# q and k kept on chip: scores of four heads on quarters of the array, one softmax in rows of queries

## The chip, the cores and the metric

The kernel runs on all 8 cores of one Trainium2 chip, each with its own program and data and without exchange between them. The metric is the device time in microseconds of the slowest core. A core has five engines that run their queues in order and wait for each other through semaphores: TensorE (PE, with its weight loads listed as PEld), VectorE (DVE), ScalarE (ACT), GpSimd (POOL) and SyncE (SP), which here issues every DMA.

## The reference

One decoder layer with normalisation behind each block. Input x is 4 x 512 x 512; a batch is shared by two cores, each of which computes 256 of the 512 rows.

```python
# causal attention, H = 16 heads of DH = 32
q, k, v = split(x @ w_qkv)
scores = einsum('bqhd,bkhd->bhqk', q, k) / sqrt(DH)
attn = softmax(where(causal, scores, -inf))
x = layernorm(x + einsum('bhqk,bkhd->bqhd', attn, v).reshape(b, t, d) @ w_o)
# cross attention: x as logits over the 512 context rows
attention = softmax(einsum('bnd,bmd->bnm', ctx @ Wq.T + bq, ctx @ Wk.T + bk))
x = layernorm(x + einsum('bln,bmn->blm', x, attention))
# BitNet FFN: ternary weights, activations in 8 bits, a Walsh-Hadamard transform before the last product
intermediate = silu(bitlinear(x, w_gate)) * bitlinear(x, w_up)          # 512 -> 2048
x = layernorm(x + h_bitlinear(intermediate, w_down))                    # 2048 -> 512
```

## The kernel before

**Order.** `layer_steps` (the function is printed below) returns one list of items by hand. Every engine walks this list and does its own part of each item, in that order, so the list is the order of all four queues. An item names a PSUM bank; `full[bank]` and `emptied[bank]` count its producers and readers, and PE waits with the next item of a bank until the bank is emptied. The eight banks are W0, W1, M0, M1, S0, S1, O0, O1. SP has its own order, written out in its block.

**Tiles.** A core has two slots s = 0, 1 of 128 query rows. Slot 0 sees 256 keys, slot 1 all 512, in key tiles `pos` 0 to 3; masks (bf16, added by a matmul with the identity) hide what is not causal. The 16 heads are four groups g of four heads j (HG = 4). q, k, v and the scores are computed at high accuracy from halves: `lower` makes lo = value - hi, and three terms lo x hi, hi x lo, hi x hi are added (`three_terms`, lines 842 to 844).

**Attention.** `k` and `q` project a group (128 features, four heads of 32 rows). `k_out` and `q_out` write hi (ACT, L544) and lo (DVE, L633) to `stage`. SP stores both to HBM (`store_stage`) and loads them again (`load_stacks`, L423) with one head's 32 rows stacked three times over partitions 0 to 95 as hi, hi, lo beside hi, lo, hi, so one matmul of 96 rows gives the three terms. Then, for each group:

- `ms`: scores with queries in partitions (L903), a mask (L905), and DVE's negated row maximum (L692). Six banks' worth.
- `mt`: the maxima turned by PE (L912) and copied by ACT into rows 96 to 99 of the stack (L563), where constant rows written by POOL select them.
- `st`: the scores again with keys in partitions, now with the maximum already subtracted (L923), a mask (L925), and ACT's exponential into `probs` (L576). A pass u covers two key tiles; `PASSES` lists them.
- `od`: products with v and with a block of ones, four heads on quarters of the columns (L941), so that o and its denominators lie in one bank; `o`: DVE's reciprocal (L702) and product (L706).

**Around it.** `energy`, `e_norm`, `aT` are the softmax of the cross attention. `abs` (ACT, L535) sums |w| over a quarter (128 x 2048) of gate, up or down (k = 0, 1, 2); `total` and `scale` form the scale, `tern` (DVE, L723 and L724) rounds a quarter to ternary bf16. A gate item needs tern (0,*), an up item tern (1,*). Quarters 0 and 1 of down are loaded after tern (0,*), quarters 2 and 3 after tern (1,*), into the memory that these free (L463). After attention: `wo` (L953), `add`, `x1T`, `xm` (L963), `xadd` (from L743), `x_quant`, `x2qT`, `x_factors`, then gate and up (L982), h1, t2, h2, yT and down.

## Time and profile before

| | us |
|---|---|
| median of 3 runs | 183.69 (183.67 to 186.02) |
| the profiled execution | 186.05 |
| its slowest core, span from first to last instruction | 184.3 |
| busy: PE, DVE, ACT, POOL | 148.2, 117.1, 91.3, 16.2 |
| DMA | 28.85 MB |

Busy times of an engine are read against the span; PE's are longer than what it needs, since matmuls overlap and their ends are modelled: what a matmul costs in a row of them is the distance from one start to the next. Seven other cores run at the same time, with spans from 176.3 to 183.7 us. Start times in the rows are counted from the first instruction of the slowest core.

### The profile page before, as it was taken

The page shows a single profiled execution, that of the slowest core. Times are in us where ns is not written, and L with a number is a line of the kernel's source. Part 1 is how long each engine was busy: PE and PEld are TensorE (multiplying, and loading weights), DVE is VectorE, ACT ScalarE, POOL GpSimd, SP SyncE. Part 2 cuts the span into 40 slices and gives each one's busy share as a digit, 9 for nine tenths or more (in the row PEclk, how much of TensorE's full clock was granted, in tenths as well). Part 3 has the DMA queues.
Part 4 walks back from the last instruction along what each step waited for, and adds up shares of the span by engine and source line. Part 5 has one row for each costly group of instructions (what it writes and reads, how often), then busy time and mean ns, then how long its engine had stood idle before and what let it go on. Part 6 is the DMA issues. An engine that isn't in the chain of part 4 may idle for free.

```text
span 184.3 us, 3386 instructions; the slowest of 8 cores (176.3 to 184.3 us)
## 1 busy us (share of the span) xinstructions
PE 148.2 (80%) x1334; PEld 117.4 (64%) x1334; DVE 117.1 (64%) x219; ACT 91.3 (50%) x149; POOL 16.2 (9%) x27
## 2 busy tenths in 40 slices
PE   7497758982999898119998798889998999977970
PEld 7375536861777766016766646565688999967760
DVE  0233729550476296005999669996777788899981
ACT  3235428556039955402869414456754435775420
POOL 4003279000000000000000000020010000000011
PEclk9999999997599999955899999999999999999996
DMA  6889985899999999999993650083000000000002
GB/s 124 130 218 383 226 285 190 213 227 297 384 196 228 277 229 192 180 223 215 366 310 117 224 235 0 0 327 132 4 0 4 0 5 0 0 4 0 0 19 98
DMA packets 9134, 28.85 MB, mean 157 GB/s; under 512 B 1280, under 2 KB 2560, under 8 KB 7424
## 3 DMA queue, kind: packets, MB, share of 16 engines
q1 hardware_dynamic: 9120, 28.64, 56.0%
q8 instruction: 11, 0.18, 0.4%
q14 instruction: 3, 0.02, 0.1%
HBM read 24.58 MB, written 3.67 MB: 153 GB/s over the span
## 4 chain that ended last, share of the span: by engine, by line
PE 37%; DMA 22%; DVE 22%; SPq 8%; ACT 5%; issue 4%; POOLq 0%; POOL 0%; DVEq 0%
DMA stack<-staged_halves 10%; DMA w_raw<-w_qkv 7%; PE bank L982 6%; DVE rounded L723 5%; DMA staged_halves<-stage 5%; PE bank L1014 4%; PE bank L903 4%; PE bank L953 4%; SPq L393 3%; PE bank L989 3%; PE bank L999 2%; PE bank L905 2%; PE bank L842 2%; PE bank L963 2%; SPq L394 2%
## 5 line engine op out<-in xcount | busy, mean ns | idle before, releaser
L692 DVE TENSOR_REDUCE neg_max<-bank 128x1 f32<-128x512 f32 (+1 forms) x24 | 16.1, 689 | 21.4 <-PE bank L905 20.9
L903 PE MATMUL bank<-stack 96*128 96x256 f32 (+1 forms) x32 | 14.7, 501 | 12.5 <-DMA stack<-staged_halves 12.4
L903 PEld LDWEIGHTS bank<-stack 96*128 96x128 f32 x32 | 8.1, 253 | 14.0 <-issue 13.1
L923 PE MATMUL bank<-stack 128*128 128x256 f32 x64 | 16.1, 349 | 0.5 <-ACT probs_b L576 0.3
L842 PE MATMUL bank<-xT_lo,wqkv_hi 128*128 128x512 f32 (+1 forms) x32 | 12.7, 397 | 3.9 <-DVE wqkv_lo L633 3.9
L576 ACT ACTIVATE probs_a<-bank 128x512 f32<-128x512 f32 x16 | 9.1, 599 | 13.5 <-PE bank L925 13.3
L923 PEld LDWEIGHTS bank<-stack 128*128 128x128 f32 x64 | 10.8, 201 | 4.2 <-issue 2.7
L633 DVE TENSOR_TENSOR wqkv_lo<-w_raw,wqkv_hi 128x1024 fp32r<-128x1024 f32 (+1 forms) x5 | 5.8, 1162 | 11.3 <-ACT wqkv_hi L519 9.5
L576 ACT ACTIVATE probs_b<-bank 128x256 f32<-128x256 f32 x16 | 5.8, 383 | 13.2 <-PE bank L925 13.2
L843 PE MATMUL bank<-xT_hi,wqkv_lo 128*128 128x512 f32 (+1 forms) x32 | 11.4, 356 | 0.0
L844 PE MATMUL bank<-xT_hi,wqkv_hi 128*128 128x512 f32 (+1 forms) x32 | 11.2, 352 | 0.0
L905 PE MATMUL bank<-masks,ident_b 128*128 128x256 bf16 x32 | 10.9, 346 | 0.0
L842 PE MATMUL bank<-wqkv_lo,xT_hi 128*128 128x512 f32 x16 | 7.4, 465 | 3.8 <-DVE wqkv_lo L633 2.6
L842 PEld LDWEIGHTS bank<-xT_lo,wqkv_hi 128*128 128x128 f32 x32 | 6.7, 211 | 5.1 <-DVE wqkv_lo L633 4.5
L497 POOL TENSOR_TENSOR rstd<-moments,row_eps 128x1 f32<-128x1 f32 x2 | 0.6, 293 | 102.7 <-DVE moments L637 102.7
L925 PE MATMUL bank<-masks,ident_b 128*128 128x256 bf16 x32 | 9.4, 292 | 0.0
L600 ACT ACTIVATE gated<-scaled 128x512 f32<-128x512 f32 x8 | 5.0, 629 | 8.6 <-DVE scaled L779 8.6
L544 ACT CAST stage<-bank 128x512 fp32r<-128x512 f32 (+1 forms) x8 | 3.6, 485 | 11.0 <-PE bank L844 10.8
L999 PE MATMUL bank<-hadamards,y1T 128*128 128x128 f32 x64 | 8.5, 281 | 0.4 <-ACT y1T L610 0.4
L535 ACT ACTIVATE absolute<-up_raw 128x2048 bf16<-128x2048 f32 x4 | 7.6, 1907 | 2.4 <-DMA up_raw<-up 2.4
L989 PE MATMUL bank<-hadamards,inner 128*128 128x128 f32 x64 | 8.7, 279 | 0.0
L982 PE MATMUL bank<-x2qT,up_t 128*128 128x128 bf16 x128 | 8.4, 219 | 0.0
(155 smaller groups left out, 380.1 us busy)
## 6 DMA issues: line engine op xcount, KB each, us to landing
gate_raw<-gate SPq DMA_DIRECT2D x4, 1024.0 KB, 11.5
up_raw<-up SPq DMA_DIRECT2D x4, 1024.0 KB, 14.4
down_raw<-down SPq DMA_DIRECT2D x4, 1024.0 KB, 8.1
staged_halves<-stage SPq DMA_DIRECT2D x8, 384.0 KB, 6.0
w_raw<-w_qkv SPq DMA_DIRECT2D x4, 512.0 KB, 11.4
stack<-staged_halves SPq DMA_DIRECT2D x8, 256.0 KB, 8.2
stack<-staged_halves SPq DMA_DIRECT2D x4, 384.0 KB, 6.7
x_raw<-x_T SPq DMA_DIRECT2D x4, 256.0 KB, 10.2
```

Of the source, the lines that this page charges most:

```text
L576: act.activation(out, scores, ACT.Exp, scale=SCALE).then_inc(emptied[bank], 1)
L692: dve.tensor_reduce(out, value, AX_X, ALU.max, negate=True).then_inc(emptied[bank], 1)
L842: pe.matmul(out, lhs[0], rhs[1], start=start, stop=False)
L843: pe.matmul(out, lhs[1], rhs[0], start=False, stop=False)
L844: return pe.matmul(out, lhs[0], rhs[0], start=False, stop=stop)
L903: pe.matmul(out[:, i * n:(i + 1) * n], stack[g][0:96, h, s * P:(s + 1) * P], stack[g][0:96, h, Q:Q + n], start=i == 0, stop=False)
L905: ins = pe.matmul(out[:, (i + 1) * n - 2 * P:(i + 1) * n], ident_b[:], masks[:, s, :], start=False, stop=i == len(heads) - 1)
L923: pe.matmul(out[:, i * Q:(i + 1) * Q], stack[g][:, j, Q + pos * P:Q + (pos + 1) * P], stack[g][:, j, 0:Q], start=i == 0, stop=False)
L925: ins = pe.matmul(out[:, :].rearrange("p (i t) -> p i t", i=2)[:, :, u * P:(u + 1) * P], ident_b[:], masks[:, 2 + u, :].rearrange("p (i t) ...
L982: ins = pe.matmul(out[:, j * P:(j + 1) * P], weight[:, c, (4 * n + j) * P:(4 * n + j + 1) * P], x2qT[:, s, c * P:(c + 1) * P], start=c == ...
L989: ins = pe.matmul(out[:, j * P:(j + 1) * P], inner[:, n, j * P:(j + 1) * P], h128, start=True, stop=True)
L999: ins = pe.matmul(out[:, j * P:(j + 1) * P], y1T[:, n % 2, j * P:(j + 1) * P], h16, start=True, stop=True)
```

## The change

The exchange with HBM goes. `k_out` and `q_out` write hi and lo to `qk`, which keeps all four groups (q scaled by 1/sqrt(DH)). `ms` takes the three terms for four heads as twelve matmuls of 32 rows, head j on rows 32j of the array and in bank `QUAD[j]`, then adds four masks. DVE takes the maximum of each bank, and ACT takes the exponential from the same scores, with the row sum as its accumulated output, so `mt`, `st` and the constant rows go. PE turns the exponentials 128 x 128 at a time (`pt`), DVE (slot 0) or ACT (slot 1) copies them to `probsT`. `od` multiplies with v, and at the end with the inverse sums as stationary operand against the identity, which spreads them over rows; ACT copies that part, DVE multiplies. The list of items up to the first gate items is written anew, with k, q, od, aT, wo, x1T, xm and total on a ring of O0 and O1, and memory is laid out anew. SP issues the loads of gate and up with no exchange between them. `rounded` has one buffer for two. Later FFN items keep their order.

```diff
-PASSES = ((0, 0), (0, 1), (1, 0), (2, 0), (3, 0), (2, 1), (1, 1), (3, 1))
-STACK_OF = (0, 1, 2, 0)
+QUAD = (W0, W1, M0, M1)
...
+    def ms(g, s):
+        return [i for j in range(HG) for i in item("ms", g, s, j, bank=QUAD[j])]
...
+    def pt(g, s, n):
+        return item("pt", g, s, n, ring=s_ring)
...
-    do(xproj[0], xproj[1], ("abs", 0, 0), k[1], q[1], ("k_out", 1), ("q_out", 1), energy[0], energy[1], ("abs", 0, 1))
...
-    do(od[3, 0], od[3, 1][:1], ("o", 3, 0), wo[0][:3], st(2, 1, 0), ("tern", 1, 0), wo[0][3:], st(2, 1, 1), ("add", 0))
-    do(st(2, 1, 2), ("tern", 1, 1), item("x1T", 0, bank=M1), st(2, 1, 3), od[2, 1][1:], st(1, 1, 0), st(1, 1, 1))
-    do(item("xm", 0, bank=M0), ("tern", 1, 2), ("tern", 1, 3), ("o", 2, 1), ("abs", 2, 0), st(1, 1, 2), st(1, 1, 3), ("xadd", 0), od[1, 1][1:], st(3, 1, 0), ("x_quant", 0), st(3, 1, 1), wo[1][0:1], st(3, 1, 2))
...
+    turns[s_ring] = turns[o_ring] = 1
+    do(item("k", 1, bank=W0), item("q", 1, bank=W1), item("xproj", 0, ring=s_ring), ("k_out", 1), item("xproj", 1, ring=s_ring), ("q_out", 1))
+    do(ms(0, 0), ("abs", 0, 0), item("energy", 0, ring=s_ring), one("k", 2), item("energy", 1, ring=s_ring), ("e_norm", 0), ("sums_inv", 0, 0))
+    do(one("q", 2), ("k_out", 2), ("e_norm", 1), item("energy", 2, ring=s_ring), ("q_out", 2), item("energy", 3, ring=s_ring))
+    do(ms(0, 1), pt(0, 0, 0), pt(0, 0, 1), ("e_norm", 2), ("e_norm", 3), ("abs", 0, 1), one("k", 3), one("q", 3), ("k_out", 3), ("q_out", 3))
+    do(("sums_inv", 0, 1), one("od", 0, 0), ms(1, 0), ("o", 0, 0), pt(0, 1, 0), pt(0, 1, 1), ("abs", 0, 2), pt(0, 1, 2), pt(0, 1, 3), ("sums_inv", 1, 0), ms(2, 0))
+    do(one("od", 0, 1), pt(1, 0, 0), pt(1, 0, 1), ("abs", 0, 3), ("o", 0, 1), one("aT", 0), ("sums_inv", 2, 0), ms(3, 0), one("od", 1, 0), pt(2, 0, 0), pt(2, 0, 1), ("o", 1, 0))
+    do(one("total", 0), ("scale", 0), ("sums_inv", 3, 0), one("od", 2, 0), ms(1, 1), pt(3, 0, 0), pt(3, 0, 1), ("o", 2, 0), ("abs", 1, 0), ("tern", 0, 0), one("od", 3, 0))
+    do(one("aT", 1), ("sums_inv", 1, 1), ("o", 3, 0), ("tern", 0, 1), one("aT", 2), one("aT", 3))
+    do(pt(1, 1, 0), pt(1, 1, 1), ms(2, 1), ("abs", 1, 1), pt(1, 1, 2), pt(1, 1, 3), ("tern", 0, 2), one("wo", 0, parts=NG))
+    do(one("od", 1, 1), ("add", 0), ("sums_inv", 2, 1), ("o", 1, 1), pt(2, 1, 0), pt(2, 1, 1), ms(3, 1), ("abs", 1, 2), ("tern", 0, 3), one("x1T", 0), pt(2, 1, 2), pt(2, 1, 3))
+    do(one("od", 2, 1), one("xm", 0), ("o", 2, 1), ("abs", 1, 3), ("xadd", 0), ("sums_inv", 3, 1), one("total", 1), ("scale", 1), ("tern", 1, 0), pt(3, 1, 0), pt(3, 1, 1), pt(3, 1, 2), pt(3, 1, 3))
+    do(("x_quant", 0), ("tern", 1, 1), one("od", 3, 1), item("x2qT", 0, ring=s_ring), ("silu_table",), ("x_factors", 0), ("o", 3, 1), ("tern", 1, 2), one("wo", 1, parts=NG), ("abs", 2, 0), ("tern", 1, 3), ("add", 1))
+    do(item("factor", 0, ring=s_ring), one("x1T", 1), ("abs", 2, 1))
...
-    do(g[0, 0], wo[1][2:], ("add", 1), item("factor", 0, ring=s_ring), ("scaled", 0, 0), g[0, 1], item("x1T", 1, bank=O1), ("silu", 0, 0), ("abs", 2, 2), up[0, 0])
-    do(("scaled", 0, 1), ("silu", 0, 1), item("xm", 1, bank=O0), ("inner", 0, 0), ("abs", 2, 3), up[0, 1], h1(0, 0), ("xadd", 1), g[0, 2], up[0, 2])
+    do(g[0, 0], ("scaled", 0, 0), g[0, 1], ("silu", 0, 0), ("abs", 2, 2), up[0, 0])
+    do(("scaled", 0, 1), ("silu", 0, 1), one("xm", 1), ("inner", 0, 0), ("abs", 2, 3), up[0, 1], h1(0, 0), ("xadd", 1), g[0, 2], up[0, 2])
...
-    stage = mem.at("stage", mem.STAGE, [P, 2, 2, Q + T], F32R)
...
+    qk = [mem.at(f"qk_{h}", mem.QK + 12 * i, [P, NG, Q + T], F32R) for i, h in enumerate(("hi", "lo"))]
+    exps = [mem.at("exps0", mem.EXPS + 8, [P, HG, Q], F32), mem.at("exps1", mem.EXPS, [P, HG, T], F32)]
+    probsT = [mem.at("probsT0", mem.TURNED + 8, [P, HG, Q], F32), mem.at("probsT1", mem.TURNED, [P, HG, T], F32)]
...
-    rounded = [mem.at(f"rounded{i}", at + 4, [P, 2048], I16) for i, at in enumerate((mem.CTX, mem.X_T))]
...
+    rounded = mem.at("rounded", mem.CTX + 4, [P, 2048], I16)
...
-            load_weights(0, 0)
-            store_stage(0)
...
-            load_weights(0, 3)
-            load_stacks(1)
...
+            load_weights(0, 0, 1, 2, 3)
+            sp.wait_ge(v_first_ready, 1)
+            sp.wait_ge(v_split_ready, KD - 1)
+            sp.wait_ge(split_ready, 2 * KD)
+            load_weights(1, 0, 1, 2)
+            sp.wait_ge(consts_ready, N_CONSTS)
             wait_full(sp, ("xproj", 0))
             wait_full(sp, ("xproj", 1))
-            store_stage(2)
-            load_weights(1, 0)
-            store_stage(3)
-            load_weights(1, 1)
+            load_weights(1, 3)
...
-            load_stacks(2)
-            load_stacks(3)
             sp.dma_start(wo_raw[:], io["w_o"]).then_inc(wo_loaded, 16)
-            load_weights(1, 2, 3)
...
-                pool.memset(stacks[n][96:128, :, 0:Q].bitcast(F32), 0.0).then_inc(stack_cleared, 1)
...
+                if kind == "ms":
+                    g, s, j = name[1:]
+                    act.wait_ge(max_ready, maxes.after(name))
+                    if g > 0:
+                        wait_full(act, ("pt", g - 1, s, j if s else j // 2))
+                    act.activation(exps[s][:, j, :], src[:, 0:Q if s == 0 else T], ACT.Exp, bias=neg_max[:, g, s, j:j + 1],
+                                   accum_out=sums_of[:, g, s, j:j + 1]).then_inc(emptied[bank], 1)
+                if kind == "od":
+                    g, s = name[1:]
+                    wait_full(act, name)
+                    if g > 0:
+                        wait_emptied(act, ("od", g - 1, s))
+                    act.copy(o_inv[:, s * P:(s + 1) * P], src[:, P:2 * P]).then_inc(inv_copied, 1)
+                if kind == "pt" and name[2] == 1:
+                    g, s, j = name[1:]
+                    wait_full(act, name)
+                    if g > 0:
+                        wait_full(act, ("od", g - 1, s))
+                    act.copy(probsT[1][:, j, :], src[:, :]).then_inc(emptied[bank], 1)
...
+                    if kind == "k_out":
...
+                        dve.wait_ge(hi_ready, halves.after(name))
+                        dve.scalar_tensor_tensor(out=qk[1][:, g, 0:Q], in0=ps[at][:, 0:Q], scalar=SCALE, in1=qk[0][:, g, 0:Q],
+                                                 op0=ALU.mult, op1=ALU.subtract).then_inc(emptied[at], 1)
...
+                    dve.tensor_reduce(neg_max[:, g, s, j:j + 1], src[:, 0:Q if s == 0 else T], AX_X, ALU.max,
+                                      negate=True).then_inc(max_ready, 1)
+                if kind == "sums_inv":
+                    g, s = name[1:]
+                    wait_emptied(dve, *[("ms", g, s, j) for j in range(HG)])
+                    dve.reciprocal(sums_inv[:, g, s, :], sums_of[:, g, s, :]).then_inc(inverted, 1)
+                if kind == "pt" and name[2] == 0:
+                    g, s, n = name[1:]
+                    wait_full(dve, name)
+                    if g > 0:
+                        wait_full(dve, ("od", g - 1, s))
+                    dve.tensor_copy(probsT[0][:, 2 * n:2 * n + 2, :].rearrange("p j t -> p (j t)"),
...
-                    wait_full(dve, ("od", g, s))
+                    dve.wait_ge(inv_copied, outs.after(("od", g, s)))
                     at = bank_of[("od", g, s)]
                     cols = slice(s * P, (s + 1) * P)
-                    link(dve.reciprocal(o_recip[:, cols], ps[at][:, P:2 * P]))
...
-                    dve.tensor_tensor(oT[:, g, cols], ps[at][:, 0:P], o_recip[:, cols], ALU.mult).then_inc(emptied[at], 1)
+                    dve.tensor_tensor(oT[:, g, cols], ps[at][:, 0:P], o_inv[:, cols], ALU.mult).then_inc(emptied[at], 1)
...
+                if kind == "ms" and name[3] == 0:
+                    g, s = name[1:3]
...
+                    quad = [("ms", g, s, j) for j in range(HG)]
+                    for other in quad[1:]:
+                        if banks[bank_of[other]].after(other) > 1:
+                            pe.wait_ge(emptied[bank_of[other]], banks[bank_of[other]].after(other) - 1)
+                    wait_emptied(pe, ("k", g), ("q", g))
+                    pe.wait_ge(consts_ready, N_CONSTS)
+                    for left, right in ((0, 1), (1, 0), (0, 0)):
+                        for j in range(HG):
+                            rows = slice(DH * j, DH * (j + 1))
+                            pe.matmul(ps[QUAD[j]][:, 0:n], qk[left][rows, g, s * P:(s + 1) * P], qk[right][rows, g, Q:Q + n],
+                                      start=(left, right) == (0, 1), stop=False)
+                    for j in range(HG):
+                        pe.matmul(ps[QUAD[j]][:, n - 2 * P:n], ident_b[:], masks[:, s, :], start=False,
+                                  stop=True).then_inc(full[QUAD[j]], 1)
+                if kind == "pt":
+                    g, s, n = name[1:]
+                    heads = (n,) if s else (2 * n, 2 * n + 1)
+                    wait_emptied(pe, *[("ms", g, s, j) for j in heads])
+                    for i, j in enumerate(heads):
+                        for pos in range(2 * s + 2):
+                            at = (2 * i + pos) * P
+                            ins = pe.transpose(out[:, at:at + P], exps[s][:, j, pos * P:(pos + 1) * P], ident[:])
                 if kind == "od":
...
+                    if g == 0 and s == 0:
+                        wait_emptied(pe, *[("v", t) for t in range(TT)])
+                    wait_emptied(pe, *[("pt", g, s, n) for n in range(2 * s + 2)])
+                    for pos in range(2 * s + 2):
+                        for j in range(HG):
+                            head = HG * g + j
+                            pe.matmul(out[DH * j:DH * (j + 1), 0:P], v_sb[:, pos, head * DH:(head + 1) * DH],
+                                      probsT[s][:, j, pos * P:(pos + 1) * P], start=pos == 0, stop=False)
+                    pe.wait_ge(inverted, inverses.after((g, s)))
+                    for j in range(HG):
+                        ins = pe.matmul(out[DH * j:DH * (j + 1), P:2 * P], sums_inv[:, g, s, j:j + 1].to_broadcast([P, DH]),
+                                        ident[:], start=False, stop=True)
```

## Rows read from the trace of the kernel before

**Rows 1.** The page's part 4: chain that ended last, shares of the span by line.

```profile
DMA stack<-staged_halves 10%; DMA w_raw<-w_qkv 7%; PE bank L982 6%; DVE rounded L723 5%; DMA staged_halves<-stage 5%; PE bank L1014 4%; PE bank L903 4%; PE bank L953 4%; SPq L393 3%; PE bank L989 3%; PE bank L999 2%; PE bank L905 2%; PE bank L842 2%; PE bank L963 2%; SPq L394 2%
```

**Rows 2.** Table of stretches: attention, busy us of each engine, then granted clock, DMA share, GB/s.

```profile
40.80:125.80 85.00, 66.90 (x662) 47.68 (x663) 54.39 (x94) 43.71 (x73) 0.95 (x2) 0.90 0.80 225
```

**Rows 3.** Timeline of PE: the two waits for stacks (start, us, instruction, idle before).

```profile
45.11 0.55 PE L903 MATMUL bank<-stack 96*128 96x256 f32 x1 [4.33 <-DMA stack<-staged_halves]
...
82.28 0.55 PE L903 MATMUL bank<-stack 96*128 96x256 f32 x1 [8.05 <-DMA stack<-staged_halves]
```

**Rows 4.** Granted clock: the page's slices of 4.6 us, then two stretches of 1 us.

```profile
PEclk9999999997599999955899999999999999999996
...
44.00:45.00 1.00, 0.00 (x0) 0.00 (x0) 0.00 (x0) 0.23 (x2) 0.00 (x0) 0.60 0.85 295
...
78.00:79.00 1.00, 0.00 (x0) 0.00 (x0) 0.00 (x0) 0.00 (x0) 0.00 (x0) 0.67 1.16 245
```

**Rows 5.** Timeline of PE: projections in fp32r, then a mask, scores, a mask.

```profile
35.08 0.39 PE L842 MATMUL bank<-xT_lo,wqkv_hi 128*128 128x512 f32 x1
...
37.80 0.28 PE L842 MATMUL bank<-xT_lo,wqkv_hi 128*128 128x256 f32 x1
...
39.23 0.40 PE L842 MATMUL bank<-xqk_lo,xqk_hi 128*128 128x512 f32 x1
...
63.57 0.28 PE L905 MATMUL bank<-masks,ident_b 128*128 128x256 bf16 x1
...
63.81 0.28 PE L905 MATMUL bank<-masks,ident_b 128*128 128x256 bf16 x1
```

**Rows 6.** Timeline of PE: column-tiled products of od (0,1).

```profile
64.03 0.42 PE L941 MATMUL bank<-probs_a,v_sb 128*32 128x128 f32 x8
64.27 0.40 PE L941 MATMUL bank<-probs_a,ones 128*32 128x128 f32 x8
64.49 0.40 PE L941 MATMUL bank<-probs_a,v_sb 128*32 128x128 f32 x8
```

**Rows 7.** Groups of instructions by line, the removed ones of DVE and ACT.

```profile
L692 DVE TENSOR_REDUCE neg_max<-bank 128x1 f32<-128x512 f32 (+1 forms) x24 | 16.1, 689 | 21.4 <-PE bank L905 20.9
...
L576 ACT ACTIVATE probs_a<-bank 128x512 f32<-128x512 f32 x16 | 9.1, 599 | 13.5 <-PE bank L925 13.3
...
L702 DVE RECIPROCAL o_recip<-bank 128x128 f32<-128x128 f32 x8 | 7.6, 954 | 0.5 <-PE bank L941 0.3
...
L576 ACT ACTIVATE probs_b<-bank 128x256 f32<-128x256 f32 x16 | 5.8, 383 | 13.2 <-PE bank L925 13.2
...
L563 ACT CAST stack<-bank 4x1024 fp32r<-4x1024 f32 x4 | 4.0, 1010 | 1.9 <-PE bank L912 1.8
```

**Rows 8.** Timeline of PE's weight loads: transposes of aT.

```profile
71.98 1.29 PEld L893 LDWEIGHTS bank<-ident,e_sb 128*128 128x128 f32 x12 [0.22 <-issue]
```

**Rows 9.** Timeline of ACT: an exponential with its sum, an abs, two exponentials without.

```profile
41.57 0.68 ACT L551 ACTIVATE e_sb<-bank,x_neg_max 128x512 f32<-128x512 f32 x1
...
42.24 1.90 ACT L535 ACTIVATE absolute<-gate_raw 128x2048 bf16<-128x2048 f32 x1
...
101.12 1.09 ACT L576 ACTIVATE probs_a<-bank 128x512 f32<-128x512 f32 x2
```

**Rows 10.** Timeline of DVE: ternary steps of up, then xadd 0.

```profile
113.80 1.28 DVE L723 TENSOR_SCALAR rounded<-up_raw,w_scale 128x2048 int16<-128x2048 f32 x1
...
115.85 1.29 DVE L723 TENSOR_SCALAR rounded<-up_raw,w_scale 128x2048 int16<-128x2048 f32 x1
...
119.10 0.68 DVE L743 TENSOR_TENSOR x<-bank,x_own 128x512 f32<-128x512 f32 x1
```

**Rows 11.** Timeline of PE: xm 1.

```profile
130.94 3.66 PE L963 MATMUL bank<-aT,x1T 128*128 128x512 f32 x8
```

**Rows 12.** The page's part 6, DMA issues: down weights (count, KB, us to landing).

```profile
down_raw<-down SPq DMA_DIRECT2D x4, 1024.0 KB, 8.1
```

**Rows 13.** Table of stretches of 1 us after the last matmul.

```profile
180.00:181.00 1.00, 0.00 (x0) 0.00 (x0) 0.07 (x2) 0.00 (x0) 0.74 (x2) 0.86 0.16 59
```

225 lines of the change are left out of this document (43 added, 182 removed).

## Prediction

> **What bounds the kernel now.** I read the chain that ended last first, because it names what releases what. It holds two DMA entries that belong to the exchange of the q and k halves with HBM: 10% of the span on loading the stacks and 5% on storing the staged halves, more than any line of an engine has [rows 1]. The table of stretches then splits the span: from 40.8 us to the first gate matmul at 125.8 us stands the attention, 85 us; the last 58.5 us are the FFN. In the first stretch PE counts as busy for 66.9 us, DVE for 54.4, ACT for 43.7: no engine is full [rows 2]. The timeline of PE shows where the holes are: it waits 4.33 us for the first stack and 8.05 us for the third, 12.4 us together [rows 3]. Each hole also costs clock: the granted clock falls to 0.50 (1.2 GHz) inside the idle time and comes back about 6 us after work has resumed (45.1 to about 51, 82.3 to about 88), so some 3 us of work are lost twice [rows 4]. So 12.4 + 6 = 18.4 us hang on the staging, if nothing else fills the place. The FFN's own work the change leaves as it is.
>
> **What the change removes.** On SP go 8 stores and 21 loads, 3.1 + 5.0 MB of the 28.6 MB of that queue. On POOL go the fills of the constant rows, which nothing later waits for. On PE, in times from one start to the next at full clock (512 columns of fp32r 0.227 us, 256 columns 0.12, twelve of each in 2.72 and 1.43 us; a mask and a 256-column matmul together 0.24, so the mask 0.12 [rows 5]; eight column-tiled records, each fp32 matmul leaving two, so one quad of four heads, 0.22 [rows 6]): ms 16 x 0.227 + 16 x 0.12 = 5.6; st 64 x 0.12 = 7.7; masks 64 x 0.12 = 7.7; mt 2; od 384 / 8 x 0.22 = 10.6. Sum 33.6 us. On DVE: 24 reductions at 0.67 = 16.1 and 8 reciprocals of 128x128 at 0.95 = 7.6. On ACT: the exponentials of st and the casts of mt, 9.1 + 5.8 + 4.0 = 18.9 [rows 7].
>
> **What it adds.** On PE 96 fp32r score matmuls on quarters of 32 rows, each with its own 128-column weight load. No row shows a row-tiled matmul. Bounds: all four quarters at once, then three rounds cost 3 x 0.12 = 0.36 us (256 keys) or 3 x 0.227 = 0.68 (512 keys); none at once, 12 x 0.12 = 1.44 or 12 x 0.227 = 2.72. The nearest rows lie between: quads on quarters of the columns pass at 0.0275 us a record [rows 6], side by side, but there a weight load has 32 columns; transposes, each with a new 128x128 fp32 weight, follow at 0.11 us, twelve in 1.3 [rows 8], and I take that as the pace of weight loads: 12 x 0.11 = 1.3 us for either length. (The Trainium skill, TensorE: Matmul & The Clock Gate, section on packing small matmuls, has matmuls of different row groups run together, four of 32 rows at 512 columns 3.07 times as fast; on the row of 0.227 that would be 12 x 0.227 / 3.07 = 0.89 us, an estimate. The column quads of this trace agree with the concurrency.) With 0.48 for four masks and 0.1 for each switch of tiling (the first column quad starts 0.22 after the start of a mask worth 0.12 [rows 5, 6]) a group of four heads costs 2.0 us, eight groups 16. Transposes 96 x 0.11 = 10.6; od 256 / 8 x 0.22 = 7.0, with switches 1.6. Sum 35 us: PE is relieved of nothing. ACT: a 512-wide exponential with its sum repeats after 0.67 us, and two without a sum take 1.09, so 0.50 each [rows 9]; 256 wide I take 0.30 + 0.17 = 0.47. So 16 x 0.67 + 16 x 0.47 = 18.2, transposed probabilities 16 x 0.49 = 7.8, o_inv 8 x 0.25 = 2: sum 28, 9 us more than before. DVE: reductions 16 x 0.64 + 16 x 0.37 = 16.2, eight copies of 512 at 0.64 = 5.1, sums_inv 1.4: 22.7, 1 us less.
>
> **Where the waits are.** A score group takes all four banks W0, W1, M0, M1, so the next group cannot begin before ACT has emptied the last of them; DVE reduces, then ACT exponentiates, one head after another. exps and probsT have one buffer per slot, so ACT's exponentials of (g, s) stand behind the transposes of (g-1, s), and with them every abs, aT and od copy queued behind on ACT. An abs takes 2.0 us of ACT with its sum [rows 9] and sits in front of copies for which PE waits. I walked the new order through the queues with these times, about 0.2 us from a matmul to its reader and 0.1 back:
>
> - To 31.8 us nothing changes. k1, q1 and the cross projections end at 38.7 (12 x 0.227 + 12 x 0.12 + 12 x 0.227); q_out 1 frees W1 at 40.5. The first scores start at **40.6**, 4.5 us earlier than the 45.1 of before [rows 3].
> - To 60.1: first bank full 1.7 later; four exps to 44.6; abs to 46.6; energies 0 and 1, e_norm, k_out 2 and the maxima of energies 2 and 3, which take turns on ACT and DVE, to 52.7; the four reductions and exps of (0,1) to 56.1; abs to 58.1; the hi and lo of k3 to 59.2; od (0,0) to **60.1**.
> - Score groups (1,0), (2,0), (3,0) then start at 60.1, 65.7, 72.0. Each period is 1.7 to the first full bank, 1.9 of exps, and what stands between: two copies, an abs and a transposed pair (5.6); od (0,1) and the pair that ACT's exps wait for (6.3); the third adds od (1,0) with its copy, o (1,0) and od (2,0) (7.0). (1,1) starts at 79.0, (2,1) at 89.3, (3,1) at 99.7. In the last two periods ACT does 2.7 of exps, 2.0 of abs and 2 of copies in series with 2.0 of scores and 1.2 of od; in the period of (1,1) PE waits instead for the copies of pt (3,0), which stand behind four reductions on DVE, and then for tern (0,0) ahead of o (3,0).
> - od (2,1) needs the copies that stand behind exps and abs (1,2) on ACT: PE, done at 103.2, sits idle to **108.4**. xm 0 ends at 113.2; before, xadd 0 starts at 119.10 [rows 10]. So 5.8 us are gained here.
> - Then it is given back. Before, all four up quarters are made ternary ahead of xadd 0. Now tern (1,0) to (1,3) come behind it, 4 x 2.05 us [rows 10], with scale 1 (0.8), x_quant and x_factors. DVE runs without a break from 113.4: xadd 2.9, scale and sums 1.0, terns 8.0, x_quant 1.4, x_factors 1.4, o 0.3, add 0.7, to 129.3. All of wo 1 and x1T 1 stand ahead of the first gate matmul on PE, so that starts at **129.9**, and xm 1 at 132.6 against 130.94 [rows 11].
> - The store queue loads down quarters 2 and 3 only after tern (1,3), at 128.5 for 118 before; they land about 8 us later [rows 12], and abs (2,2) holds silu (0,1) on ACT: 0.5 more. [...]
>
> Without clock effects the end is 184.3 + 1.7 + 0.5 = 186.5. The hole of 5.2 us is longer than the 3.5 and 4.5 us for which PE had idled when the clock fell before (idle from 40.8 and from 74.2) [rows 3, 4], and what follows it (od, xm 0, 4.8 us of PE) is on the path: 3 us by the rows of before. Span 189.5, 5.2 over the profiled 184.3. The profiled run itself took 186.05, 1.3% over the median of 183.69, so I add the difference to the median: **188.9 us**.
>
> **Rivals.** (a) The holes go and nothing takes their place: 183.7 - 18.4 = 165.3. For it: PE's remaining work after 60.1 is some 43 us, ACT's 45, DVE's 46, against 70 walked, so a better overlap than mine has room. Against: the order puts the three in series. It decides once 8.9 of the waits in the walk vanish; I give 0.26 to all of 165 to 180, **faster**. (b) The quarters run fully at once: the six groups on the path gain 3 x 0.94 + 3 x 0.62 = 4.7 us, 184.2, or 181.2 if the hole then leaves the clock up: 0.22. (c) No concurrency: 3 x 1.4 = 4.2 us more, 193.1; 0.07. (d) The clock falls in more places. The walk has two more holes of 3.5 and 3.6 us, at 117.4 and 125.8, and the last fall of before came already about 2 us after the last matmul [rows 13]. Each costs up to 3 us: 191.9 to 194.9; 0.08. (The Trainium skill, same page, section on PE-mode transpose, has transposes not count as activity for the clock; with 10.6 us of transposes that would speak for (d). Twelve transposes ran here from 71.98 on with the clock still up [rows 4, 8], too short a burst to tell.) That the staging is not really removed is excluded: no DMA of it is left.
>
> **How the numbers follow.** The forecast as worked holds 0.37, between 185 and 191, of which 0.06 lies under 187.4. About 2% is what a measurement of this kernel tells from no change, 180.0 to 187.4. Faster 0.26; same 0.22 + 0.06 = 0.28; slower 0.31 + 0.07 + 0.08 = 0.46. From 174 to 195 the range leaves out the half of (a) that is furthest off and little else. The forecast's own range is 185 to 191.
>
> **What would show it.** First scores near 40.6; score matmuls 0.11 apart; a score group every 6 to 10 us; idle PE before od (2,1) behind ACT's transposed copies; a granted clock of 0.50 after it; DVE without idle time from xadd 0 to add 1; gate at about 130 to 133. It is wrong if the score groups follow each other in under 5 us, or if terns run earlier than xadd 0.

## The result and the profile after

The changed kernel takes 193.98 us (median of 4 runs, 192.73 to 195.95), the kernel before 184.31 us on the same chip: ratio 1.0487, 95% interval 1.0374 to 1.0599, so **slower**. The profiled execution took 193.55 us, its slowest core 191.8. Some executions of any kernel here run slower on one half of the chip at a lower clock; ratios compare only undisturbed ones, of which one experiment below has two of four (PE kept warm) and one a single one of six (only the abs moved), while its medians are over all.

The page of the changed kernel: busy times, two of its rows of slices (PE's busy share and granted clock in tenths, 4.8 us a slice), the shares of the chain, and the groups that are new (busy us, mean ns, idle time before them and who ended it).

```profile
PE 148.7 (78%) x1254; PEld 119.7 (62%) x1254; DVE 113.3 (59%) x234; ACT 101.2 (53%) x201; POOL 7.4 (4%) x17
...
PE   7594979959879676659958097394998999968980
...
PEclk9998899988979999787987979879799999996999
...
PE 44%; DVE 23%; ACT 12%; DMA 7%; issue 7%; SPq 6%; POOLq 0%; POOL 0%; ACTq 0%; DVEq 0%
...
L485 ACT ACTIVATE exps<-bank,neg_max 128x256 f32<-128x256 f32 (+1 forms) x32 | 18.1, 578 | 11.4 <-DVE neg_max L616 8.8
L616 DVE TENSOR_REDUCE neg_max<-bank 128x1 f32<-128x256 f32 (+1 forms) x32 | 15.6, 550 | 11.7 <-PE bank L845 11.7
L865 PE MATMUL bank<-probsT,v_sb 128*32 128x128 f32 x192 | 7.8, 300 | 13.6 <-ACT probsT L502 9.3
```

The stacks are gone from the chain [rows 1]; in their place stand DVE and ACT. PE's busy time has not shrunk (148.7 us, 148.2 before), though part of it now runs at half clock. Each engine now waits for another: ACT 8.8 us for maxima, DVE 11.7 for masks, PE 9.3 for ACT's copies. The staging's two long holes [rows 3] have become many short ones, and the digit of the clock is below 9 in fifteen slices, against six before [rows 4].

The table of stretches of the changed kernel: attention, FFN, and four of the eight places at half clock (columns as in [rows 2]).

```profile
40.80:132.80 92.00, 66.67 (x599) 47.80 (x600) 55.55 (x118) 55.51 (x127) 0.97 (x2) 0.87 0.21 79
132.80:191.80 59.00, 50.06 (x530) 45.65 (x527) 42.32 (x97) 29.10 (x49) 2.27 (x6) 0.94 0.15 45
41.00:45.00 4.00, 4.00 (x24) 3.05 (x21) 2.11 (x5) 2.84 (x9) 0.00 (x0) 0.57 1.01 369
79.00:83.00 4.00, 4.00 (x36) 2.56 (x28) 1.75 (x5) 1.10 (x4) 0.00 (x0) 0.58 0.01 4
109.00:113.00 4.00, 2.93 (x41) 2.44 (x42) 0.11 (x1) 1.44 (x4) 0.00 (x0) 0.58 0.75 252
123.00:127.00 4.00, 3.11 (x8) 1.70 (x9) 3.76 (x10) 2.46 (x4) 0.00 (x0) 0.57 0.00 0
```

The first row answers to [rows 2]: 92.0 us for 85.0, ACT busy for 12 us more, PE and DVE about as before. 7.0 of the 7.5 us of span are lost there.

PE's timeline in the changed kernel: first scores, one group of four heads at 256 keys, the start of the next, one group at 512, then the last waits before the gate.

```profile
40.74 0.39 PE L842 MATMUL bank<-qk_lo,qk_hi 32*128 32x256 f32 x4 [1.94 <-issue]
...
61.76 0.39 PE L842 MATMUL bank<-qk_lo,qk_hi 32*128 32x256 f32 x4
...
62.32 0.61 PE L845 MATMUL bank<-masks,ident_b 128*128 128x256 bf16 x4
...
66.64 0.39 PE L842 MATMUL bank<-qk_lo,qk_hi 32*128 32x256 f32 x4
...
90.28 0.51 PE L842 MATMUL bank<-qk_lo,qk_hi 32*128 32x512 f32 x4
90.62 0.40 PE L842 MATMUL bank<-qk_hi,qk_lo 32*128 32x512 f32 x4
90.85 0.40 PE L842 MATMUL bank<-qk_hi 32*128 32x512 f32 x4
91.18 0.61 PE L845 MATMUL bank<-masks,ident_b 128*128 128x256 bf16 x4
...
110.07 1.94 PE L865 MATMUL bank<-probsT,v_sb 128*32 128x128 f32 x32 [5.39 <-ACT probsT L502]
112.36 4.02 PE L891 MATMUL bank<-aT,x1T 128*128 128x512 f32 x8
...
123.89 0.59 PE L897 MATMUL bank<-ident_b,x2q 128*128 128x128 bf16 x4 [3.01 <-DVE x2q L696]
124.27 4.86 PE L881 MATMUL bank<-wo_raw,oT 128*128 128x512 f32 x8
132.31 0.63 PE L886 MATMUL bank<-ident,x_own 128*128 128x128 f32 x4 [2.96 <-DVE x_own L666]
132.78 2.92 PE L910 MATMUL bank<-x2qT,gate_t 128*128 128x128 bf16 x32
...
137.09 3.65 PE L891 MATMUL bank<-aT,x1T 128*128 128x512 f32 x8
```

The walk's main places are found: first scores 40.74 (predicted 40.6), the hole before od (2,1) 5.39 us and ended by ACT's copy (predicted 5.2), gate 132.78 (129.9), xm 1 137.09 (132.6; 130.94 before [rows 11]). wo 1 takes 4.86 us, where xm 1, also eight matmuls of 512 columns, takes 3.65 at full clock. One sign of being wrong that the prediction named also shows, once: group (2,0) starts 4.88 us after (1,0) (66.64 after 61.76), less than the 5 us it set.

DVE's timeline in the changed kernel, from xadd 0 to add 1.

```profile
116.43 0.69 DVE L677 TENSOR_TENSOR x<-bank,x_own 128x512 f32<-128x512 f32 x1 [3.25 <-PE bank L891]
...
120.18 1.29 DVE L657 TENSOR_SCALAR rounded<-up_raw,w_scale 128x2048 int16<-128x2048 f32 x1
...
130.75 0.69 DVE L658 TENSOR_SCALAR up_t<-rounded 128x2048 bf16<-128x2048 int16 x1
131.48 0.69 DVE L666 TENSOR_TENSOR x_own<-bank,x_own 128x512 f32<-128x512 f32 x1
```

xadd 0 starts 2.7 us earlier than the 119.10 of before [rows 10], and DVE is then busy without a gap until add 1, with four terns of up inside: the give-back that the walk named.

### The profile page after: what moved, and what is told of

It is laid out like the page before. It is cut to its first block, busy times and chain, and to the rows that moved or that the text cites. A ratio compares the mean times of both kernels' runs of the same rounds, so it can differ in the third digit from the quotient of the medians.

```text
span 191.8 us, 3325 instructions; the slowest of 8 cores (184.4 to 191.8 us)
## 1 busy us (share of the span) xinstructions
PE 148.7 (78%) x1254; PEld 119.7 (62%) x1254; DVE 113.3 (59%) x234; ACT 101.2 (53%) x201; POOL 7.4 (4%) x17
## 4 chain that ended last, share of the span: by engine, by line
PE 44%; DVE 23%; ACT 12%; DMA 7%; issue 7%; SPq 6%; POOLq 0%; POOL 0%; ACTq 0%; DVEq 0%
DMA w_raw<-w_qkv 7%; PE bank L910 6%; DVE rounded L657 5%; PE bank L891 4%; PE bank L942 4%; PE bank L776 4%; PE bank L777 4%; PE bank L778 3%; ACT exps L485 3%; PE bank L865 3%; PE bank L842 3%; ACT absolute L461 3%; PE bank L927 2%; PE bank L855 2%; PE bank L917 2%
## 5 line engine op out<-in xcount | busy, mean ns | idle before, releaser
L485 ACT ACTIVATE exps<-bank,neg_max 128x256 f32<-128x256 f32 (+1 forms) x32 | 18.1, 578 | 11.4 <-DVE neg_max L616 8.8
L616 DVE TENSOR_REDUCE neg_max<-bank 128x1 f32<-128x256 f32 (+1 forms) x32 | 15.6, 550 | 11.7 <-PE bank L845 11.7
L865 PE MATMUL bank<-probsT,v_sb 128*32 128x128 f32 x192 | 7.8, 300 | 13.6 <-ACT probsT L502 9.3
L855 PE MATMUL bank<-ident,exps 128*128 128x128 f32 x96 | 14.3, 294 | 4.0 <-ACT e_sb L476 2.1
L855 PEld LDWEIGHTS bank<-ident,exps 128*128 128x128 f32 x96 | 11.6, 150 | 5.8 <-ACT probsT L502 2.5
L502 ACT COPY probsT<-bank 128x512 f32<-128x512 f32 x16 | 8.8, 601 | 3.6 <-PE bank L855 3.6
L910 PE MATMUL bank<-x2qT,gate_t 128*128 128x128 bf16 x128 | 9.3, 233 | 0.0
L927 PEld LDWEIGHTS bank<-hadamards,y1T 128*128 128x128 f32 x64 | 8.5, 210 | 0.7 <-ACT y L540 0.6
L910 PEld LDWEIGHTS bank<-x2qT,up_t 128*128 128x128 bf16 x128 | 8.5, 104 | 0.6 <-issue 0.6
L910 PEld LDWEIGHTS bank<-x2qT,gate_t 128*128 128x128 bf16 x128 | 8.6, 106 | 0.1
```

The source lines that it names most:

```text
L485: act.activation(exps[s][:, j, :], src[:, 0:Q if s == 0 else T], ACT.Exp, bias=neg_max[:, g, s, j:j + 1], accum_out=sums_of[:, g, s, j:j + ...
L616: dve.tensor_reduce(neg_max[:, g, s, j:j + 1], src[:, 0:Q if s == 0 else T], AX_X, ALU.max, negate=True).then_inc(max_ready, 1)
L855: ins = pe.transpose(out[:, at:at + P], exps[s][:, j, pos * P:(pos + 1) * P], ident[:])
L865: pe.matmul(out[DH * j:DH * (j + 1), 0:P], v_sb[:, pos, head * DH:(head + 1) * DH], probsT[s][:, j, pos * P:(pos + 1) * P], start=pos == 0 ...
L910: ins = pe.matmul(out[:, j * P:(j + 1) * P], weight[:, c, (4 * n + j) * P:(4 * n + j + 1) * P], x2qT[:, s, c * P:(c + 1) * P], start=c == ...
L927: ins = pe.matmul(out[:, j * P:(j + 1) * P], y1T[:, n % 2, j * P:(j + 1) * P], h16, start=True, stop=True)
```

## The experiments

Times are medians; ratios are to the kernel before, run on the same chip beside each. Its own median lay between 184.31 and 186.34 us on these chips, so a difference in us between two experiments is good to 1 or 2 us. The changed kernel stands at 1.0487.

### The kernel before without the latency of the exchange

```diff
-STACK_OF = (0, 1, 2, 0)
+STACK_OF = (0, 1, 0, 1)
...
-                heads = staged[g].rearrange("(j p) h n -> p j h n", p=DH)
+                heads = staged[NG].rearrange("(j p) h n -> p j h n", p=DH)
...
+            sp.dma_start(staged[NG], wqkv[0][:, 0, :].rearrange("p (h n) -> p h n", h=2).bitcast(F32)).then_inc(fixed_stored, 16)
             load_weights(0, 0)
+            sp.wait_ge(fixed_stored, 16)
+            load_stacks(0)
             store_stage(0)
             load_weights(0, 1)
-            load_stacks(0)
+            load_stacks(1)
```

> The kernel before, with the latency of the exchange taken away: the stacks are filled once from fixed data early on and used by two groups each, so the scores are those of other data; stores still run, loads are halved. If the two waits for stacks (12.4 us) and the two stretches of low clock behind them (3 us each) are all that the exchange costs and nothing takes their place, the time falls by 18 us, to about 166. If other waits were hidden behind them, it falls by less than 10, to 175 or more.

177.82 us, ratio 0.9664 (0.9616 to 0.9712). The kernel leaves out the reading back of the staged halves, so its scores are those of other data and its output is not the layer's; PE does the same work, stores still run, loads are halved and come in another order. PE's waits in it, and ACT's work ahead of the last of them:

```profile
40.88 0.35 PE L893 MATMUL bank<-stack 96*128 96x256 f32 x1 [1.11 <-DMA stack<-staged_halves]
...
50.83 0.60 PE L902 MATMUL bank<-ident,neg_max 128*4 128x128 f32 x4 [2.39 <-DVE neg_max L682]
...
55.86 1.91 ACT L523 ACTIVATE absolute<-gate_raw 128x2048 bf16<-128x2048 f32 x1 [6.82 <-DMA gate_raw<-gate]
...
57.88 1.00 ACT L553 CAST stack<-bank 4x1024 fp32r<-4x1024 f32 x1
...
59.03 0.77 PE L913 MATMUL bank<-stack 128*128 128x256 f32 x2 [3.95 <-ACT stack L553]
```

The two waits for stacks shrink from 12.4 to 1.1 us, and 6.2 us (3.4% of 184.3) come off, not 18.4. Waits for maxima and for their copy into the stack, 6.3 us, appear in their place. But the copy, at 57.88, stands behind an abs that itself waited 6.82 us for its quarter of gate, and in the kernel before no abs of gate waits for a load: one more set of stack loads now goes ahead of these quarters. So part of the 3.95 us is made by this run's own order of loads; the 6.2 us is probably less than the latency is worth, and how much less is open.

### The kernel before with PE kept busy in its two waits

```diff
+FILL = {(0, 0, 0): 30, (2, 0, 0): 60}
...
+                    for _ in range(FILL.get((g, s, j), 0)):
+                        pe.matmul(out[:, 0:2 * P], ident_b[:], masks[:, 0, :], start=True, stop=True)
```

> The kernel before, with 30 and 60 additional matmuls of 256 columns (bf16, 0.12 us each, their result is overwritten) on PE while it waits for the first and the third stack, so that PE is busy for some 3.6 and 7.2 us of the two waits of 4.33 and 8.05 us. The prediction put 6 us of the 18.4 that hang on the staging down to the clock falling in these waits. If so, this kernel gains up to 6 us: 178 to 181. Rival: other waits take the place of the work done faster, as they did when the exchange was taken away (177.8, only 6 us better): 182 to 184.

183.11 us, ratio 0.9941 (0.9889 to 0.9994). The waits for stacks in its timeline of PE are down to the rest:

```profile
46.09 0.38 PE L906 MATMUL bank<-stack 96*128 96x256 f32 x1 [2.27 <-DMA stack<-staged_halves]
...
80.31 0.38 PE L906 MATMUL bank<-stack 96*128 96x256 f32 x1 [0.86 <-DMA stack<-staged_halves]
```

The clock lost in these holes is worth about 1 us of the whole (0.1 to 2 by the interval), not 6. That work done sooner waits at the next stack is the likely reason; no run tests it.

### Heads in turn, and heads one by one

The first edit only changes the order in which the twelve score matmuls are written, the second also puts each head's mask behind its three terms.

```diff
-                    for left, right in ((0, 1), (1, 0), (0, 0)):
-                        for j in range(HG):
+                    for j in range(HG):
+                        for left, right in ((0, 1), (1, 0), (0, 0)):
...
-                    for j in range(HG):
                         pe.matmul(ps[QUAD[j]][:, n - 2 * P:n], ident_b[:], masks[:, s, :], start=False,
```

> The changed kernel with the score matmuls ordered head by head, so that three matmuls on one quarter of the rows follow each other and neighbours mostly can't overlap. If the quarters really run at once in the changed kernel and scores stand on the path, a group costs up to 12 x 0.12 or 12 x 0.227 us instead of 0.56 or 0.9, six groups on the path: up to 8 us more, about 200. If weight loads at 0.11 us set the pace either way, or if ACT and DVE hide the scores, it stays within 2 us of 194.

193.42 us, ratio 1.0512 (1.034 to 1.0684), as the changed kernel. PE's timeline of it lists the group of (2,1) just as there, four heads to a round:

```profile
90.01 0.53 PE L842 MATMUL bank<-qk_lo,qk_hi 32*128 32x512 f32 x4
90.35 0.41 PE L842 MATMUL bank<-qk_hi,qk_lo 32*128 32x512 f32 x4
90.58 0.42 PE L842 MATMUL bank<-qk_hi 32*128 32x512 f32 x4
90.93 0.61 PE L845 MATMUL bank<-masks,ident_b 128*128 128x256 bf16 x4
```

So the written order of the heads costs nothing, and this run does not take the concurrency away. The other one does:

> The changed kernel, but head by head the three score terms are followed at once by that head's mask, a matmul over the whole array. If the speed of a score group (0.56 us for twelve matmuls of 256 keys, 0.92 for 512 in the trace of the changed kernel) comes from quarters that run at the same time, even when issued head by head, then a full-array matmul between two heads takes it away: a group costs 4 x (3 x 0.12 + 0.12) = 1.9 us for 256 keys instead of 1.0, and 4 x (3 x 0.227 + 0.12) = 3.2 instead of 1.4. Part of it is covered, because the first bank is now full after 0.5 to 0.8 us instead of 0.7 to 1.1, and DVE (0.34 and 0.60 us a maximum) and ACT (0.45 and 0.67 a head) follow head by head: for 256 keys the last bank comes 0.9 later and ACT needs 1.8 for the four, for 512 keys 1.8 later against 2.7. So I expect 0 to +3 us over the 194 of the changed kernel. If weight loads or single matmuls set the pace and not the quarters, the time of a group stays and the time is at or under that of the changed kernel.

213.61 us, ratio 1.1528 (1.1385 to 1.1671). One head of a group at 512 keys, and the start of the next, in its timeline of PE:

```profile
54.26 0.49 PE L842 MATMUL bank<-qk_lo,qk_hi 32*128 32x512 f32 x1
54.59 0.39 PE L842 MATMUL bank<-qk_hi,qk_lo 32*128 32x512 f32 x1
54.83 0.39 PE L842 MATMUL bank<-qk_hi 32*128 32x512 f32 x1
55.15 0.28 PE L844 MATMUL bank<-masks,ident_b 128*128 128x256 bf16 x1
55.37 0.50 PE L842 MATMUL bank<-qk_lo,qk_hi 32*128 32x512 f32 x1
```

A head takes 1.11 us (55.37 - 54.26), a group 4.4 instead of 1.4; at 256 keys 0.76 and 3.0 instead of 1.0. Over eight groups 4 x 3.0 + 4 x 2.0 = 20 us, and the time grew by 19.6. My expectation of 0 to 3 was a miss: the pieces cost more. Without concurrency, 12 x 0.12 and 12 x 0.227 us for 0.56 and 0.90 are 4 x 0.88 + 4 x 1.82 = 10.8 of the 20; the rest comes with the masks between the heads, where each head goes from quarters to the full array and back (mask 0.32 us behind the last term, next head 0.22 behind a mask worth 0.12). The mean clock is lower as well (0.839 on the slowest core, 0.910 there), so how much of the 20 was covered by other work is not shown.

### PE kept warm in the holes of the changed kernel

Dummy matmuls of 512 columns on the item's own bank, ahead of ten items, with their counts (an eleventh has 0).

```diff
+FILL = {("pt", 0, 0, 0): 3, ("pt", 0, 0, 1): 4, ("pt", 0, 1, 2): 7, ("od", 0, 1): 4, ("od", 2, 0): 0, ("od", 3, 0): 9, ("od", 1, 1): 8,
+        ("od", 2, 1): 23, ("od", 3, 1): 3, ("x2qT", 0): 13, ("x1T", 1): 12}
...
+                for _ in range(FILL.get(name, 0) if part == 0 else 0):
+                    pe.matmul(out[:, :], ident_b[:], masks[:, 0:2, :].rearrange("p a b -> p (a b)"), start=True, stop=True)
```

> The changed kernel with matmuls that compute nothing needed, put into PE's waits ahead of ten items (86 of 512 columns in bf16, 0.22 us each, fewer than fill the waits). If the low clock after the holes costs time of its own, as the stretches of 0.50 in the trace say, the time falls by 4 to 8 us, to 186 to 190. If the holes alone set the time and the clock is paid beside the path, it stays at 193 to 195.

189.39 us, ratio 1.0179 (0.9929 to 1.043): 4.6 us under the changed kernel by the medians, 5.7 by the ratios. The interval is wide and overlaps that of the changed kernel (1.0374 to 1.0599), so the gain is likely and its size is not settled. In the table of stretches its attention has a mean clock of 0.97, against 0.87:

```profile
40.80:127.00 86.20, 75.92 (x666) 49.30 (x665) 53.94 (x114) 54.21 (x124) 0.97 (x2) 0.97 0.23 84
```

### The terns of up ahead of xadd 0

DVE also takes the sums of |up|, so that they don't queue on ACT.

```diff
-                if kind == "abs":
+                if kind == "abs" and name[1] != 1:
...
+                if kind == "abs" and name[1] == 1:
+                    q = name[2]
+                    dve.wait_ge(ffn_loaded[1][q], 16)
+                    dve.tensor_reduce(abs_sum[:, 1, q:q + 1], raw[1][q], AX_X, ALU.add,
+                                      apply_absolute_value=True).then_inc(up_summed, 1)
...
-    do(one("od", 2, 1), one("xm", 0), ("o", 2, 1), ("abs", 1, 3), ("xadd", 0), ("sums_inv", 3, 1), one("total", 1), ("scale", 1), ("tern", 1, 0), pt(3, 1, 0), pt(3, 1, 1), pt(3, 1, 2), pt(3, 1, 3))
+    do(one("od", 2, 1), one("xm", 0), ("o", 2, 1), ("tern", 1, 2), ("tern", 1, 3), ("xadd", 0), ("sums_inv", 3, 1), pt(3, 1, 0), pt(3, 1, 1), pt(3, 1, 2), pt(3, 1, 3))
```

> The changed kernel with the sums of |up| taken by DVE in its idle time instead of by ACT, and all four ternary quarters of up made ahead of xadd 0. If DVE's unbroken run from xadd 0 to add 1 (8.2 us of it for up's ternary steps) is what gives the gain back, the time falls by 5 to 9 us, to 185 to 189. If the run only hides PE's own chain (x2qT, wo 1), or the work is missed on DVE earlier, it falls by less than 2.

184.82 us, ratio 0.9972 (0.991 to 1.0035): 9.2 us under the changed kernel, level with before. In its timeline of DVE the last tern of up starts ahead of xadd 0, which is not late for it; PE's first gate matmul follows 9.8 us later, where the changed kernel took 16.4 (116.43 to 132.78):

```profile
114.14 1.29 DVE L663 TENSOR_SCALAR rounded<-up_raw,w_scale 128x2048 int16<-128x2048 f32 x1
...
116.25 0.69 DVE L683 TENSOR_TENSOR x<-bank,x_own 128x512 f32<-128x512 f32 x1
...
126.09 1.95 PE L919 MATMUL bank<-x2qT,gate_t 128*128 128x128 bf16 x32
```

So 6.5 us come from this stretch. Another 3.3 lie behind the first gate matmul (55.7 us to the end for 59.0), where the clock does not fall in this run (1.00 for 0.94). The edit takes 7.6 us of sums off ACT as well, so it is not a test of the terns' place alone.

### Only the abs moved

```diff
-    do(ms(0, 1), pt(0, 0, 0), pt(0, 0, 1), ("e_norm", 2), ("e_norm", 3), ("abs", 0, 1), one("k", 3), one("q", 3), ("k_out", 3), ("q_out", 3))
-    do(("sums_inv", 0, 1), one("od", 0, 0), ms(1, 0), ("o", 0, 0), pt(0, 1, 0), pt(0, 1, 1), ("abs", 0, 2), pt(0, 1, 2), pt(0, 1, 3), ("sums_inv", 1, 0), ms(2, 0))
+    do(ms(0, 1), pt(0, 0, 0), pt(0, 0, 1), ("e_norm", 2), ("e_norm", 3), one("k", 3), one("q", 3), ("k_out", 3), ("q_out", 3))
+    do(("sums_inv", 0, 1), one("od", 0, 0), ms(1, 0), ("o", 0, 0), pt(0, 1, 0), pt(0, 1, 1), pt(0, 1, 2), pt(0, 1, 3), ("abs", 0, 3), ("sums_inv", 1, 0), ms(2, 0))
...
-    do(pt(1, 1, 0), pt(1, 1, 1), ms(2, 1), ("abs", 1, 1), pt(1, 1, 2), pt(1, 1, 3), ("tern", 0, 2), one("wo", 0, parts=NG))
+    do(pt(1, 1, 0), pt(1, 1, 1), ms(2, 1), pt(1, 1, 2), pt(1, 1, 3), ("abs", 1, 0), ("tern", 0, 2), one("wo", 0, parts=NG))
```

> The changed kernel with nothing but eight entries of the list moved: the sums of |gate| and |up| (1.9 us of ACT each) go to places where ACT waits anyway, behind q_out 1, behind the first maxima, behind k_out 2, and behind transposed copies instead of ahead of them. Theory of the walk (PE waits for copies queued behind an abs): the sum over the queues gives first scores of (3,1) 4 us earlier, xm 0 and the first gate matmul 6 us earlier: 188 us. Rival (the abs fill time in which ACT waits for maxima anyway, so they cost nothing where they are): 193 to 195.

188.83 us, ratio 1.0244 (1.013 to 1.0357): 5.2 us by the medians, 4.5 by the ratios, close to the 6 that the walk of the queues gave.

### Only the attention's small items moved

```diff
-    do(ms(0, 1), pt(0, 0, 0), pt(0, 0, 1), ("e_norm", 2), ("e_norm", 3), ("abs", 0, 1), one("k", 3), one("q", 3), ("k_out", 3), ("q_out", 3))
-    do(("sums_inv", 0, 1), one("od", 0, 0), ms(1, 0), ("o", 0, 0), pt(0, 1, 0), pt(0, 1, 1), ("abs", 0, 2), pt(0, 1, 2), pt(0, 1, 3), ("sums_inv", 1, 0), ms(2, 0))
...
+    do(one("k", 3), one("q", 3), pt(0, 0, 0), pt(0, 0, 1), ("k_out", 3), ("q_out", 3), pt(0, 1, 0), pt(0, 1, 1), ms(1, 0), ("sums_inv", 1, 0), one("od", 0, 0), pt(1, 0, 0))
+    do(("abs", 0, 2), pt(1, 0, 1), ms(2, 0), one("od", 1, 0), ("abs", 0, 3), one("aT", 0), ("o", 0, 0), pt(2, 0, 0), ("o", 1, 0), pt(0, 1, 2), pt(2, 0, 1), ("sums_inv", 2, 0))
```

> The changed kernel with only the attention's own small items moved in the list (pt, od, o, sums_inv, aT), everything else in its place, the abs and the terns too: the pairs of transposes stand ahead of the next group's scores, or behind them where the copy does not hold up exponentials, and each od stands behind later transposes, so that PE has work while DVE or ACT copies. Theory (the largest part of the gain of the new order lies here, the abs being worth 5 as measured): the sum over the queues ends 13 us before that of the changed kernel: 179 to 183. Rival (the abs and terns are what holds the copies up, whatever the order of the attention's items): 188 to 192.

177.64 us, ratio 0.9608 (0.9537 to 0.9679): 16.3 us from the order of transposes and products alone, more than the 13 expected. Here k 3 and q 3 no longer stand behind transposes that wait for energies, pairs of transposes go ahead of the next group's scores, so that their copies run while PE does scores, and od (0,1) stands behind other work. Which of these moves gives how much was not tried.

### The whole list in a new order

Same instructions, same tiles; only the list from k 1 to the first half of the FFN is new. The groups now run (0,0), (0,1), (1,0), (2,0), (1,1), (3,0), (2,1), (3,1). The middle of the list, from the end of (0,0) to xm 0:

```diff
+    do(("abs", 0, 3), pt(1, 0, 0), pt(1, 0, 1), ms(2, 0), one("od", 1, 0), ("o", 0, 0), pt(0, 1, 2), ("o", 1, 0), pt(2, 0, 0), one("aT", 0), ms(1, 1), pt(0, 1, 3))
+    do(pt(2, 0, 1), one("aT", 1), one("total", 0), ms(3, 0), one("od", 0, 1), ("sums_inv", 2, 0), pt(1, 1, 0), ("scale", 0), ("o", 0, 1), pt(1, 1, 1), one("aT", 2), ("abs", 1, 0))
...
+    do(one("od", 3, 0), ("abs", 1, 2), ("o", 3, 0), pt(1, 1, 3), ms(2, 1), one("wo", 0, parts=NG), ("abs", 1, 3), ("add", 0), one("od", 1, 1), ("tern", 0, 3), pt(2, 1, 0), pt(2, 1, 1))
+    do(one("x1T", 0), ("o", 1, 1), ms(3, 1), pt(2, 1, 2), ("sums_inv", 2, 1), one("total", 1), ("scale", 1), ("tern", 1, 0), ("sums_inv", 3, 1), pt(2, 1, 3), one("xm", 0), one("od", 2, 1))
```

> The changed kernel with the same work in the same tiles, and only the list of items from k 1 to the first half of the FFN in a new order: each slot's groups alternate, so that exponentials of one slot run while PE turns and multiplies the other; abs fill ACT's waits; wo 0, x1T 0 and xm 0 come before the last groups; both q projections come ahead of k 2. If the waits are a matter of order (rival (a) of the prediction: the holes go and nothing takes their place, 165 us), a sum over the queues with the durations of the trace leaves PE 9 us of waits from 31.8 us on instead of 35, and the first gate matmul at 99 us instead of the 125 that the same sum gives for the changed kernel (trace: 132.8, with the clock's losses): 26 us off 194, about 168, less if fewer holes also keep the clock up. If instead the engines block each other whatever the order (PE, ACT and DVE in series within a group), it stays above 185.

**161.05 us** (159.42 to 161.56), ratio 0.8705 (0.8588 to 0.8822): 13% under the kernel before. The table of stretches of its slowest core (span 157.6), attention (its first gate matmul starts at 98.93) and then all from 40 to 139 us:

```profile
40.80:98.90 58.10, 52.93 (x567) 37.35 (x566) 49.20 (x110) 51.44 (x122) 0.97 (x2) 1.00 0.33 124
40.00:139.00 99.00, 89.96 (x990) 71.10 (x988) 82.94 (x175) 75.59 (x164) 1.77 (x4) 1.00 0.26 97
```

The attention takes 58.1 us for the 92.0 of the changed kernel, the FFN 58.7 for 59.0. PE is busy for 91% of that attention and DVE for 85%, where the changed kernel had 72% and 60%; the clock does not fall there.

The same with the groups in the old sequence; where slot 0 has three in a row:

```diff
+    do(("abs", 0, 3), ("o", 0, 0), ms(2, 0), pt(1, 0, 0), pt(1, 0, 1), ("sums_inv", 1, 0), one("od", 0, 1), ("e_norm", 3), ("o", 0, 1), one("od", 1, 0), ("sums_inv", 2, 0), ("abs", 1, 0))
+    do(pt(2, 0, 0), pt(2, 0, 1), ms(3, 0), one("od", 2, 0), ("o", 1, 0), pt(3, 0, 0), ("o", 2, 0), ("abs", 1, 1), one("aT", 0), pt(3, 0, 1), ("sums_inv", 3, 0), ms(1, 1))
```

> The kernel with the new order again, but with the eight groups in the sequence of the changed kernel, (0,0), (0,1), (1,0), (2,0), (3,0), (1,1), (2,1), (3,1); what is placed anew is only what stands between the groups (transposes, products, abs, terns, copies, wo, x1T, xm, the projections). Theory A (what counts is what is queued between the groups): the sum over the queues leaves PE 10 us of waits, as with the alternating groups: 160 to 164. Theory B (it needs exponentials of one slot beside the products of the other, because exps and probsT have one buffer a slot): three groups of slot 0 and then three of slot 1 in a row wait for their buffers, and it lies at 170 or above.

162.57 us, ratio 0.8832 (0.8771 to 0.8893): theory A. The one buffer a slot is no limit; what stands between the groups is.

Another order without a long wait of PE; the same stretch:

```diff
+    do(ms(1, 0), one("q", 3), pt(0, 1, 2), ("q_out", 3), ("abs", 0, 2), one("od", 0, 0), pt(1, 0, 0), ("e_norm", 1), pt(0, 1, 3), ms(1, 1), pt(1, 0, 1), ("o", 0, 0))
+    do(("e_norm", 2), one("k", 3), ("sums_inv", 1, 0), ("k_out", 3), ("abs", 0, 3), one("od", 1, 0), ("sums_inv", 0, 1), ("e_norm", 3), ms(2, 0), one("od", 0, 1), ("o", 1, 0), pt(2, 0, 0))
```

> Another order of the same items, chosen so that PE has no wait of over 0.8 us between 31.8 us and the second half of the FFN, where the first new order has one of 2.1 us (before the scores of (3,0)), in which the clock falls. The sum of the work is the same and the sum over the queues ends at the same time. If a wait of 2 us costs PE a further 1 to 2 us in clock, this kernel is that much faster: 159 to 160. If not: 161.

161.69 us, ratio 0.876 (0.8714 to 0.8805): no gain. In the profiled run of the first new order the clock stays up across the one wait of 2.10 us, and not down as my expectation had it, so there was nothing to save:

```profile
65.26 0.39 PE L837 MATMUL bank<-qk_lo,qk_hi 32*128 32x256 f32 x4 [2.10 <-ACT exps L480]
```

At last the first new order with the edit of the heads one by one:

```diff
-                    for left, right in ((0, 1), (1, 0), (0, 0)):
-                        for j in range(HG):
+                    for j in range(HG):
+                        for left, right in ((0, 1), (1, 0), (0, 0)):
...
-                    for j in range(HG):
```

> The kernel with the new order (161.05 us), and in it the scores head by head, each with its mask at once, as in the run of the changed kernel that came out 19.6 us slower. In that run's trace a head cost 0.76 us for 256 keys and 1.11 for 512, so a group 3.0 and 4.4 us instead of 1.0 and 1.4: 4 x 2.0 + 4 x 3.0 = 20 us more of PE in all. If PE has become the bound of the new order, with little idle time left, most of the 20 shows again: the sum over the queues gives +15, some of it going into waits that exist now: 174 to 181. If DVE or ACT bounds it (DVE is busy for 71% of the span), the loss stays under 10: 166 to 171.

188.02 us, ratio 1.0174 (0.9989 to 1.0359): 27 us more, beyond the 20 of PE's work: other work covers little or nothing of it, so PE is the bound of this order, and the lower clock adds to it. Twelve us of its table of stretches:

```profile
73.00:85.00 12.00, 12.00 (x75) 8.93 (x76) 4.31 (x12) 5.04 (x17) 0.00 (x0) 0.50 0.00 0
```

## Why the prediction was right, and where it was not

The sign held; 193.98 lies inside the whole range, near its upper end, and above the 185 to 191 that the forecast gave for itself. By the spans of the profiled runs the step is 7.5 us for 5.2 forecast. The steps behind the sum were not all right, and the sign is partly luck: with the score groups at their measured cost, 3.5 us less as worked out below, the same sum gives 185.4, which by the prediction's own bounds is "same".

- **What hangs on the staging: missed.** "12.4 + 6 = 18.4 us" counted each hole at full length and its clock on top. Measured: 6.2 us without the latency, in a run that also held back a gate quarter, and about 1 us for the clock in these holes. What a wait hides has to be walked in the kernel before too, not only in the one after.
- **PE is relieved of nothing, ACT has 9 us more, DVE 1 less:** as busy times this looks right (148.7, 101.2 and 113.3 for 148.2, 91.3 and 117.1), but for PE two errors cancel. The score groups are cheaper than in the sum, and half clock makes the rest longer: the same instructions in the new order, where the clock seldom falls, count 134.8 us. So PE was relieved of work after all.
- **The walk of the waits: right in its places.** Scores, the hole before od (2,1), xadd 0, DVE's unbroken run, the gate, each within 3.1 us; xm 1 is 4.5 late. Groups less than 5 us apart, its sign of being wrong, came once (4.88), and the walk held behind it. That DVE's run is where the gain goes back is borne out: with the terns ahead of xadd 0 the way from there to the first gate matmul is 6.5 us shorter, of 9.2 in all, though that edit also took the sums of up off ACT. That abs sit in front of copies is borne out by the run that moved nothing else: 5.2 us, and intervals that do not overlap.
- **The score group: missed.** "12 x 0.11 = 1.3 us for either length", the pace of weight loads, was the wrong neighbour. Twelve matmuls take 0.56 us at 256 keys (61.76 to 62.32) and 0.90 at 512 (90.28 to 91.18): the loads are hidden, and the quarters run at once. That is close to rival (b), which took 0.36 and 0.68 and put its worth at 4.7 us; by the measured times it is 3 x 0.76 + 3 x 0.42 = 3.5 us on the path. So the rest of the forecast was too low by 3.5 us on top of what it missed the result by. On 0.227 a round, 12 x 0.227 / 0.90 is a factor of 3.0. (By the Trainium skill, TensorE: Matmul & The Clock Gate, Part 3 on packing small matmuls, four tiles of 32 rows at 512 columns run 3.07 times as fast; the trace agrees.)
- **The clock: missed.** "Clock effects" stood for one fall, 3 us. The trace has eight stretches of 3 to 3.7 us at half clock between 41 and 137 us, rival (d) and more. Keeping PE busy in the holes gave back 4.6 us by the medians, with part of the falls left. That the errors in score cost and clock cancelled (3.5 too much, and some 5 too little) is arithmetic from these runs; it was not measured apart.
- **Rival (c), no concurrency, "193.1": undersized by far.** Its 4.2 us was counted from the wrong 1.3 us a group; from the measured 0.56 and 0.90 the same rival is 3 x 0.88 + 3 x 1.82 = 8.1 us. Taking the concurrency away by a mask behind each head cost 19.6, but that also adds two changes of tiling a head and a lower clock.
- **Rival (a) was a matter of order.** "The order puts the three in series" was the argument against it, and it is what the runs found: the same instructions in another order take 161.05 us, under the 165.3 of that rival. What made the difference was the order, not only the two holes that the rival counted. Of the 33 us, the small items of the attention alone give 16.3, the abs alone 5.2, and the rest comes only with all of it (these parts were not shown to add). Whether the kernel before would gain from an order found in the same way was not tried; its run without the exchange's latency stays at 177.82.

(The Trainium skill, TensorE: Matmul & The Clock Gate, Part 4 on PE-mode transpose, has transposes not count as PE being busy in the same way; this was weighed for rival (d). No run here shows it at work: the new order has the same 96 transposes of probabilities and stands at a clock of 1.00 from 40 to 139 us.)

## What to carry to other kernels

A change that removes a transfer and also rewrites the order is two changes: time them apart before judging either, because here the work was good for 161 us and the order it came in made it 194. Where engines hand small pieces to each other, do as the faster orders here did: put the producer of the next copy ahead of the long matmul group, put long side work (1.9 us sums, 2 us roundings) where its engine waits anyway, and look at what stands first in each queue rather than at busy shares. A long wait that looks expensive hides other waits. Its price is what a run without it shows, here 6.2 us of the 18.4 counted for it; and look in such a run for waits that it makes itself, as the late quarter of gate here.

## What the runs showed of the hardware that I had not expected

- Four matmuls on quarters of 32 rows, each with weights of its own, start a new round every 0.11 to 0.23 us at 256 keys and 0.23 to 0.34 at 512, and do so also when written head by head. Whether the compiler or the engine brings them side by side, the trace doesn't tell. With one full-array matmul between the heads it ends: a head then takes 0.76 and 1.11 us.
- The clock can fall while PE never waits. With the heads one by one it stood at 0.50 for 12 us with PE busy for 12.00 of them, while the same work with quarters side by side ran at 1.00 from 40 to 139 us. In the changed kernel five of the eight falls began within 1.3 us after PE had resumed from waits of only 1.21 to 2.14 us (1.94 before 40.74, the clock down from about 41.7); in the new order it did not fall across one of 2.10.
